# A two-layer decoder on eight cores: bf16 products that nothing reads in front of some of TensorE's waits

**Trace summary.** How to read it: one execution, slowest core, us unless ns; L and a number is a source line. 1 busy time by engine, 2 the same in 40 slices (tenths; PEclk the granted TensorE clock), 3 DMA queues, 4 the chain that set the end, 5 groups by cost and what they waited for, 6 DMA issues and landing times.

```text
span 350.1 us, 7769 instructions; the slowest of 8 cores (344.9 to 350.1 us)
## 1 busy us (share of the span) xinstructions
PE 306.9 (88%) x3085; PEld 227.0 (65%) x3085; DVE 260.3 (74%) x689; ACT 192.5 (55%) x421; POOL 115.6 (33%) x108
## 2 busy tenths in 40 slices
PE   2978899899999968499997788997998989999994
PEld 1525776788888843144432434786898856899993
DVE  5698788875575786929999999989613689944386
ACT  2477665576527207268537398674597437754230
POOL 2000055746477610669402420005600850022210
PEclk9986899999999996789999899998599899999999
DMA  5246457430000000000200000000000000000001
GB/s 149 82 136 172 121 174 150 148 123 2 0 2 4 0 0 1 0 0 2 45 0 0 2 1 2 3 4 2 2 4 4 2 1 0 5 2 0 2 1 32
DMA packets 11120, 12.04 MB, mean 34 GB/s; under 512 B 3350, under 2 KB 8774, under 8 KB 11084
## 3 DMA queue, kind: packets, MB, share of 16 engines
q1 hardware_dynamic: 10364, 11.22, 11.9%
q10 hardware_dynamic: 720, 0.33, 0.4%
HBM read 11.27 MB, written 0.27 MB: 33 GB/s over the span
## 4 chain that ended last, share of the span: by engine, by line
PE 61%; DVE 27%; ACT 4%; issue 3%; POOL 1%; DMA 1%; SPq 0%; DVEq 0%; ACTq 0%
PE ps L600 7%; DVE all_lanes L1163 4%; PE ps L1585 4%; PE ps L1594 4%; DVE delta_x L1367 3%; DVE delta_prod L1357 3%; DVE delta_qk L1322 3%; PE ps L876 3%; PE ps L1008 3%; PE ps L282 3%; PE ps L1458 2%; PE ps L900 2%; PE ps L988 2%; DVE window_top L345 2%; PE ps L1445 2%
## 5 line engine op out<-in xcount | busy, mean ns | idle before, releaser
L1138 POOL TENSOR_TENSOR delta_norm<-delta_norm,minus_half 128x8 f32<-128x8 f32 x8 | 13.1, 1643 | 56.7 <-DVE delta_norm L1190 56.5
L876 PE MATMUL ps<-delta_wv,delta_xT 128*128 128x512 f32 x64 | 29.0, 600 | 0.1
L201 POOL TENSOR_TENSOR rstd<-spread,minus_half 128x1 f32<-128x1 f32 x24 | 13.2, 552 | 42.8 <-DVE spread L194 42.6
L1777 POOL TENSOR_TENSOR quant_n<-quant_n,quantised_w 128x576 f32<-128x576 f32 x8 | 11.0, 1408 | 44.5 <-DVE quantised_w L1721 44.5
L1163 DVE TENSOR_TENSOR all_lanes<-ps,all_lanes 128x512 f32<-128x512 f32 x32 | 20.3, 684 | 6.6 <-PE ps L911 6.2
L1131 POOL TENSOR_TENSOR all_lanes<-all_lanes,delta_beta 128x1024 f32<-128x1024 f32 x8 | 15.1, 1896 | 30.5 <-ACT all_lanes L1050 30.5
L1367 DVE TENSOR_TENSOR delta_x<-delta_x,delta_prod 128x30 f32<-128x30 f32 (+14 forms) x60 | 21.6, 360 | 1.7
L988 PE MATMUL ps<-all_lanes 64*64 64x64 f32 x384 | 22.1, 224 | 0.0
L1357 DVE TENSOR_TENSOR delta_prod<-delta_x 128x30 f32<-128x30 f32 (+14 forms) x60 | 20.8, 346 | 1.8
L876 PEld LDWEIGHTS ps<-delta_wv,delta_xT 128*128 128x128 f32 x64 | 11.7, 190 | 14.6 <-issue 13.3
L988 PEld LDWEIGHTS ps<-all_lanes 64*64 64x64 f32 x384 | 20.5, 138 | 0.5 <-ACT all_lanes L1096 0.3
(11 more groups left out here) (302 smaller groups left out, 866.8 us busy)
## 6 DMA issues: line engine op xcount, KB each, us to landing
delta_wv<-in_L_attn_conv SPq DMA_DIRECT2D x4, 512.0 KB, 5.4
quant_n<-in_L_ffn_expert_w SPq DMA_DIRECT2D x1, 1024.0 KB, 7.3
early_context_wkv<-in_L_xattn_Wkv SPq DMA_DIRECT2D x1, 512.0 KB, 4.8
routed_w<-in_L_ffn_w1T SPq DMA_DIRECT2D x1, 512.0 KB, 4.1
routed_w<-in_L_ffn_w3T SPq DMA_DIRECT2D x1, 512.0 KB, 3.7
routed_w<-in_L_ffn_w2T SPq DMA_DIRECT2D x1, 512.0 KB, 4.6
early_delta_raw<-in_L_attn_WqkvT SPq DMA_DIRECT2D x2, 256.0 KB, 3.3
delta_wz<-in_L_attn_WzT SPq DMA_DIRECT2D x1, 512.0 KB, 3.9
```

What stands on the lines that cost most here:

```text
L876: mm = nc.tensor.matmul(bank(T, b, h), D_.xT[:, b, k:k + 128], D_.wv[:, k, 512 * h:512 * h + 512], start=(k == 0), stop=(k == 3))
```

**Old kernel.**

- time, median of 3 runs: 351.94 us (349.91 to 352.28)
- the profiled execution's own time: 351.88 us
- span of its slowest core, 3: 350.1 us, mean granted TensorE clock 0.939
- spans of the other cores: 344.9 to 348.1 us, clock 0.953 to 0.968
- TensorE, matmuls: 306.9 us busy, 88% of the span
- VectorE, ScalarE, GpSimd: 260.3, 192.5, 115.6 us busy
- chain that ended last: TensorE 61%, VectorE 27%, ScalarE 4%

**Task.**

```python
# layer 0, local attention, 16 heads of 8, window of 64
attn = softmax(scores)                                # -inf outside the window
ctx = jnp.einsum('bhlw,bhlwd->bhld', attn, v_win)
x = x + ctx.transpose(0, 2, 1, 3).reshape(Bx, Lx, D_OUT) @ Wo
...
# layer 1, gated delta rule, 16 value heads of 64, 128 steps
def step(Sst, inp):
    q_t, k_t, v_t, g_t, b_t = inp
    Sst = Sst * jnp.exp(g_t)[..., None, None]
    kv = jnp.einsum('bhkv,bhk->bhv', Sst, k_t)
    delta = (v_t - kv) * b_t[..., None]
    Sst = Sst + k_t[..., None] * delta[..., None, :]
    return (Sst, jnp.einsum('bhkv,bhk->bhv', Sst, q_t))
```

**Change tried.** A helper issues full 128x128 by 512 products in bf16 into bank 0 of a sequence's PSUM tile; nothing reads them. Three stand in front of each `oT_ps` of the window stage, two in front of each `first` of the second half, one in front of each `solve0` of the second half. The order of all other work is the same.

```diff
+def keep_busy(nc, T, b, k, times):
+
+    for _ in range(times):
+        nc.tensor.matmul(bank(T, b, k), T.identb[:, :], T.delta.causal[:, :], start=True, stop=True)
...
         def oT_ps(b):
+            pe.wait_ge(*T.delta.small_in)
+            keep_busy(nc, T, b, 0, 3)
             pe.wait_ge(*st.done("vector", "o", b))
             nc.tensor.transpose(bank(T, b, 0, 0, 128), o[b][:, :], T.ident[:, :]).then_inc(st.tensor[b], 1)
...
             def step(b):
                 pe.wait_ge(*st.done("vector", "p.1", b))
                 pe.wait_ge(*st.done("scalar", "keep_hT.0" if h else "silu_z.1", b))
+                if h:
+                    keep_busy(nc, T, b, 0, 2)
                 pe.wait_ge(*inverse.done("vector", f"turned.{h}"))
...
         def solve0(h):
             def step(b):
                 pe.wait_ge(*st.done("scalar", f"silu_v.{h}", b))
+                if h:
+                    keep_busy(nc, T, b, 0, 1)
                 pe.wait_ge(*st.done("scalar", f"join.{h}", b))
                 pe.wait_ge(*inverse.done("vector", "zeros"))
```

**After the run.** The edit cost 1.1% of the run time.

| | before | after |
|---|---|---|
| time, median | 351.12 us (349.91 to 352.28, 4 runs) | 354.78 us (354.64 to 355.04, 4 runs) |
| ratio | | 1.0106, 95% interval 1.0064 to 1.0148 |
| TensorE, matmuls of the profiled core | 306.9 us, 3085 instructions | 310.0 us, 3109 instructions |

What follows compares the result with a forecast made beforehand. TensorE was taken to set the pace in both places. Window 1.5, joins 1.2 and solves 0.2, less 0.9 of clock given back, made plus 2.0 us: 353.9 us, between 350.0 and 357.0.

Steps and rivals of the forecast that it cites:

- Window, plus 1.5: Window transposes: of twelve products three fit the 0.84 us idle stretch, the other nine are 2.0 us, a little hidden: plus 1.5.
- Joins, plus 1.2: Second half's joins: eight products, 1.8 us, where TensorE has no free time and ScalarE is busy too: plus 1.2 us.
- Solves, plus 0.2: Second half's solves, 262 to 270 us: four products, 0.9 us, nearly all inside TensorE's 0.9 us free time: plus 0.2.
- Clock, minus 0.9 as given back: Behind the products, 275 to 280 us, clock granted 0.69: a bit over half of the 1.6 us lost comes back.
- The way to the other side: Products keep the slowest core from both late falls, 1.6 us at 275 and about 2.5 around 245: minus 1.2, 350.7 us.
- The forecast's suspicion: Late clock falls, around 245 and 275 us: which core falls to half clock, and when, looks like a matter of phase.

**Why the prediction came out as it did.**

The forecast was 353.9 us, plus 2.0; 354.78 was measured, plus 3.7. The main cause: **the added products cost their own time almost everywhere, and on balance the clock gives nothing back.** A fall is here a stretch in which TensorE's granted clock is 0.50. At full clock the kernel takes 1.5 us more at the window's transposes (11.0 to 12.5 us), 1.3 more in the joins (12.4 to 13.7) and 0.8 more in the solves (8.9 to 9.7), on every core that can be compared. That is 3.6 us, and the time rose by 3.7.

Two things here are partly luck. The forecast time lies within 0.9 us of the measured one, but its sum is 1.7 us short; it started from 351.94 us, and with a fourth execution the median before is 351.12. And the own time meets the measured difference so closely only after gains and losses: the slowest cores of the two profiles (350.1 and 353.0 us) differ by 1.5 us at the window's transposes, 1.2 in the joins, with a fall of the clock in both, and 0.8 in the solves; 1.2 us come back behind the solves, and 0.7 are lost ahead of the window's transposes and between them and the joins, where nothing was changed. The forecast gave 0.63 to a change within 1% and 0.24 to slower by more; the ratio is 1.0106, and its interval (1.0064 to 1.0148) has both.

- **Window, plus 1.5: right.** Nine of twelve products fall where TensorE had no wait, and each group of three pushes the next transpose by 0.65 us; of these 1.95 us about 0.45 are hidden. Nothing later swallowed it: the stretch from there to the joins took 189.8 us on the average core before and 189.7 after.
- **Joins, plus 1.2: right, measured 1.3 at full clock.** TensorE had no idle time there (busy 11.99 of 12.00 us before, 12.00 after), so eight products of 0.22 us, 1.8, had only ScalarE's work to hide behind.
- **Solves, plus 0.2 because the 0.9 us of products fit 0.9 us of idle time: wrong, the first step that failed.** It was 0.8 in every kernel with these products at full height. A sum of idle time over a stretch was set against a sum of products, and the places were not compared. The waits of TensorE in the kernel before, core 6, 257 to 267 us (engine and line, what it waited for, us, times, longest):

```profile
PE ps L965 <- ACT all_lanes L1096: 0.7, 1, 0.7
PE ps L955 <- ACT delta_nb L1087: 0.3, 1, 0.3
```

  L955 is `solve0`, behind the added product; L965 is the carry, which waits for ScalarE's copy of that solve. The larger wait cannot be filled ahead of the solve: the product delays the solve, the solve the copy, and the copy the carry. In the kernel after the same wait is as long as before (L977 is the carry there; core 3, 260 to 270 us):

```profile
PE ps L977 <- ACT all_lanes L1108: 0.7, 1, 0.7
```

  Nor do all four products stand in that stretch. The first comes some 8 us earlier, in the joins, where it cost nothing (12.4 us at full clock with it and without). The other three cost the 0.8 us, 0.27 each, more than 0.22. With one the next solve starts 0.32 us after the product's start, in the timeline of core 3 after:

```profile
267.14 0.39 PE L185 MATMUL ps<-delta_causal,identb 128*128 128x512 bf16 x1
267.46 0.27 PE L967 MATMUL ps<-delta_v,delta_nb 64*64 64x64 f32 x1
```

- **Clock, minus 0.9 as given back: wrong on balance, the second step that failed.** The fall at 275 us does go on the slowest core (granted 0.69 there before, 1.00 after), which is worth 1.2 us, and with the solves' products alone it was on none of eight cores (before: four). That the solves' products remove it is not shown: with the window's and the joins' products and none at the solves, seven of eight cores had a whole clock there too. Against it stands the fall around 245, which starts ahead of the joins' products: it was on six cores instead of four, and the joins' stretch of such a core takes 15.0 to 16.5 us where it took 14.1 before. Over the executions the mean granted clock of the cores is 0.9565 (4 executions) against 0.9582 (17 of before). The average core is longer by 4.6 us, 1.0 over the products' own 3.6; the slowest by 3.9 on average, 0.3 over.
- **The way to the other side, both late falls gone and 350.7 us: it did not come.** With all 24 products no core of the profile went without one of the two falls; before, four did.

The forecast's suspicion, that which core falls and when goes with something other than the work, was right in kind and too small as a number. With the window's products alone the kernel took 356.3 to 358.4 us, more than with all of them (354.6 to 355.0), and within one execution its cores took 346.3 to 354.8; the cores with a whole clock in the joins and behind the solves took 346.3 and 346.7. The Trainium skill, TensorE: Matmul & The Clock Gate, in the section What's actually happening of Part 1, says that the activity monitor's window runs freely and is not restarted with a kernel, so the point of a transition varies. The trace agrees with that much: eight cores with one program fell at different places, 344.9 to 350.1 us before. Which delay leads to which fall stays open. Cores with a fall in the joins' stretch are 31 of 40 in the five kernels with the window's products and 10 of 24 in the three without them, one execution each; that 1.5 us of delay some 190 us earlier is the reason was not tested on its own.

**What to carry to other kernels.**

Price a filler product at the instruction it delays, not against the idle time of a stretch: if the wait that follows depends on the delayed work, it is not covered. Before adding work to hold the clock, cut every core's time at fixed instructions and separate cores with a fall from cores without; here the cores of one profiled execution lay 3.2 to 8.5 us apart, and the terms argued about were 0.8 to 1.5. Look at the average core beside the slowest: taking the joins' products out of this change left the slowest core where it was and made the average one 1.7 us shorter. And compare a part alone with the whole: on the slowest core one of the three parts of this change was slower than all of it, which no sum of own times would have told.

**What the runs showed of the hardware.**

- Half clock can last while TensorE is busy. With the window's products alone, core 7 had 12.00 us busy of 12.00 from 272 to 284 us at 0.50, and with the joins' products alone five cores of eight were at 0.50, and busy for 8.00 of 8.00 us, from 272 to 280 us. Of core 7's 12 us transposes were 2.2 us, the rest products. The Trainium skill, TensorE: Matmul & The Clock Gate, in the table of What's actually happening, lists sustained busyness as what brings the full 2.4 GHz; by busy time as these records count it, that did not hold here.
- A fall did not need a long wait. Ahead of the fall around 245 us on core 3 before, TensorE's only waits of note from 236 to 246 us were 1.27 and 1.11 us; the clock fell at 242.8, and from 236 to 242.7 TensorE was busy for 4.32 us:

```profile
238.27 0.27 PE L965 MATMUL ps<-all_lanes 64*64 64x64 f32 x1 [1.11 <-ACT all_lanes L1096]
241.62 1.14 PE L976 MATMUL ps<-all_lanes,delta_nb 64*64 64x64 f32 x16 [1.27 <-DVE all_lanes L1171]
```

- Behind the solves the clock was whole on eight cores of eight with products on 32 rows and columns, and on six of eight with products on 128. In cost the two differ: the small ones were cheaper between small products (0.5 instead of 1.3 us in the joins) and dearer between full ones (2.2 instead of 1.5 us at the window's transposes, a round of three products and a transpose taking 1.01 us against 0.76). The Trainium skill, TensorE: Matmul & The Clock Gate, Part 3 on packing small matmuls, says that products at different 32x32 tiles of the array run concurrently; the trace agrees, with a small added product and the join's own starting at 247.85 and 247.86 us.
